# A fused transformer kernel: transposes in halves of 64 rows, wider evacuations, a shorter Newton iteration, and work moved between engines

### What does this kernel compute?

```python
DEPTH, HEADS, DIM_HEAD, WINDOW = 6, 16, 64, 32

def attn_layer(x, Wqkv, qs, ksc, Wo):
    q, k, v = jnp.split(x @ Wqkv, 3, -1)          # 3 x 1024 columns
    q, k, v = (sh(q), sh(k), sh(v))               # 16 heads of 64
    q = l2norm(q) * qs
    k = l2norm(k) * ksc
    q = q * cos * scale + rotate_half(q) * sin * scale
    inv = 1.0 / scale
    k = k * cos * inv + rotate_half(k) * sin * inv
    out = local_attention(q, k, v)                # softmax over 64 slots
    return out @ Wo

for i in range(DEPTH):
    x = attn_layer(shift_tokens(x), ...) + x
    x = ffn_layer(shift_tokens(x), ...) + x
return layernorm(x + ...)
```

### What was edited?

- Transposes by halves: each 128x128 transpose of keys, queries, probabilities and outputs becomes two of 64 rows, in alternating row groups, each into its own bank; the banks come as pairs.
- Wide evacuations: what ScalarE copied bank by bank (keys, queries, probabilities, outputs, values) is one instruction over two banks; so are VectorE's normalising of the output and its sums of squares, by pairs of chunks. `sq` and `tmp` have four chunks instead of two.
- The inverse norm takes 9 dependent operations instead of 12, with another iteration; a constant factor is folded into the rotation tables.
- x lo (x less x hi) is computed on GpSimd, between the rotation adds of a tile and its multiplications by the norms, instead of on VectorE at the start of a step.
- On VectorE a step now sums the squares of the keys, rotates the queries, normalises the output, and then sums the squares of the queries; before, all four sums stood ahead of the rotation of the queries.
- On ScalarE the next tile's x hi is copied behind the wide copy of the values instead of between the two halves.
- The loop body of all engines but TensorE has four tiles instead of two.

```diff
@@ -83,9 +83,9 @@
         diag_lo = sb("diag_lo", [P, N], F32R)
-        sq = sb("sq", [P, 2, CW])
+        sq = sb("sq", [P, QC, CW])
         rt = sb("rt", [P, 2, QC, CW])
-        tmp = sb("tmp", [P, 2, CW])
+        tmp = sb("tmp", [P, QC, CW])
         ss = sb("ss", [P, QC, 8])
...
@@ -128,8 +128,8 @@
 
-        bank = [ctx.enter_context(nc.psum_tensor(f"bank{i}", [P, CW], F32)) for i in range(8)]
-        pu, pt, ps, px = bank[0:2], bank[2:4], bank[4:6], bank[6:8]
+        pu, pt, ps, px = (ctx.enter_context(nc.psum_tensor(f"p{name}", [P, 2, CW], F32)) for name in ("u", "t", "s", "x"))
+        bank = [two[:, i, :] for two in (pu, pt, ps, px) for i in range(2)]
 
...
@@ -271,9 +276,13 @@
             with eng.Fori(1, B) as b:
-                with eng.Fori(0, NT // 2) as h:
-                    for j in range(2):
-                        attend("loop", j, l * TPL + b * NT + h * 2, l, b, h)
+                if short:
+                    with eng.Fori(0, NT // 2) as h:
+                        for j in range(2):
+                            attend("loop", j, l * TPL + b * NT + h * 2, l, b, h)
+                else:
+                    for j in range(NT):
+                        attend("loop", j, l * TPL + b * NT, l, b, 0)
             n = l * B
@@ -360,7 +369,7 @@
 
-                sp.wait_ge(v_evac, 2 * t + 2)
+                sp.wait_ge(v_evac, t + 1)
                 for dst, src in value_copies(q):
@@ -411,6 +420,13 @@
 
+            def split_x(slot, t, l, pos):
+
+                at = slice(slot * P, (slot + 1) * P)
+                pool.wait_ge(xt_ready, t + l + 1)
+                pool.tensor_tensor(x_lo[:, at], xs_all[:, bass.ds(pos, P)], x_hi[:, at].bitcast(F32), ALU.subtract)\
+                    .then_inc(x_split, 1)
+
             def attention_step(part, j, t0, l, b, h):
@@ -418,7 +434,8 @@
                         pool.wait_ge(u_read, t * QC + c + 1)
-                        pool.tensor_tensor(r, r, tmp[:, c % 2, :], ALU.add).then_inc(rope_done, 1)
+                        pool.tensor_tensor(r, r, tmp[:, c, :], ALU.add).then_inc(rope_done, 1)
+                    split_x(1 - j % 2, t + 1, l, next_tile(j, b))
                     pool.wait_ge(newton, (t + 1) * NEWTON)
@@ -464,12 +481,14 @@
             def meet(l, n):
+                split_x(0, l * TPL + TPL, l + 1, 0)
                 tables(l + 1)
                 attention_step("first", 0, l * TPL + TPL, l + 1, 0, 0)
 
             tables(0)
             for c in range(UC):
                 split(0, c)
+            split_x(0, 0, 0, 0)
             layers(pool, attention_step, ffn_step, meet, split)
@@ -556,31 +575,31 @@
                 if heads[0] == 0:
-                    pe.wait_ge(qk_evac, t * QC + QC)
+                    pe.wait_ge(qk_evac, t * 2 + 2)
                     if part != "first" or j > 0:
                         pe.wait_ge(exp_done, t * 2)
                     for par in range(2):
-                        nc.tensor.matmul(ps[par][:, :], idb[:, :],
+                        nc.tensor.matmul(ps[:, par, :], idb[:, :],
                                          band[:, bass.ds(start, 1), :].to_broadcast([P, PAIRS, SLOTS]),
                                          start=True, stop=False)
                 for c in heads:
                     for i in range(WPT):
                         for par in range(2):
                             row = HALF * par
-                            mm = nc.tensor.matmul(ps[par][w * i:w * i + w, c * SLOTS:(c + 1) * SLOTS],
+                            mm = nc.tensor.matmul(ps[w * i:w * i + w, par, c * SLOTS:(c + 1) * SLOTS],
                                                   qT[row:row + DH, j % 2, c, w * i:w * i + w],
                                                   keys(row, c, j % 2 * P + w * i),
                                                   start=False, stop=(c == PAIRS - 1))
                 if heads[-1] == PAIRS - 1:
                     mm.then_inc(s_done, 1)
 
-            def three_terms(bank_, j, c, done):
+            def three_terms(g, j, c, done):
                 at = slice(j % 2 * P, (j % 2 + 1) * P)
                 hi, lo = x_hi[:, at], x_lo[:, at]
                 w_h, w_l = w_hi[:, c * CW:(c + 1) * CW], w_lo[:, c * CW:(c + 1) * CW]
-                nc.tensor.matmul(bank_[:, :], lo, w_h, start=True, stop=False)
-                nc.tensor.matmul(bank_[:, :], hi, w_l, start=False, stop=False)
-                nc.tensor.matmul(bank_[:, :], hi, w_h, start=False, stop=True).then_inc(done, 1)
+                nc.tensor.matmul(pu[:, g, :], lo, w_h, start=True, stop=False)
+                nc.tensor.matmul(pu[:, g, :], hi, w_l, start=False, stop=False)
+                nc.tensor.matmul(pu[:, g, :], hi, w_h, start=False, stop=True).then_inc(done, 1)
 
@@ -589,43 +608,44 @@
                     elif part != "first" or j > 1:
-                        pe.wait_ge(v_evac, t * 2 - 3 + c)
-                    three_terms(pu[c % 2], j, c, u_done)
+                        pe.wait_ge(v_evac, t - 1)
+                    three_terms(c % 2, j, c, u_done)
 
             def project_values(j, t, turned_next):
 
                 for g in range(2):
                     pe.wait_ge(u_read, (t + int(turned_next)) * QC + 3 + g)
-                    three_terms(pu[g], j, QC + g, vu_done)
+                    three_terms(g, j, QC + g, vu_done)
+
+            def transpose_halves(pair, tile_of, done):
+
+                for i in range(8):
+                    for g in range(2):
+                        rows = slice(g * HALF, (g + 1) * HALF)
+                        mm = nc.tensor.transpose(pair[:, g, i * HALF:(i + 1) * HALF], tile_of(i, rows), idn[rows, rows])
+                mm.then_inc(done, 1)
 
             def turn(j, t, part, cs):
 
-                for c in cs:
-                    pe.wait_ge(norm_done, t * QC + c + 1)
-                    if c >= 2:
-                        pe.wait_ge(qk_evac, t * QC + c - 1)
-                    elif part != "first":
-                        pe.wait_ge(ot_evac, (t - 2) * 2 - (1 - c))
-                    for i in range(4):
-                        mm = nc.tensor.transpose(pt[c % 2][:, i * P:(i + 1) * P],
-                                                 rt[:, j % 2, c, i * P:(i + 1) * P], idn[:, :])
-                    mm.then_inc(tr_done, 1)
+                if cs[0] == 2:
+                    pe.wait_ge(qk_evac, t * 2 + 1)
+                elif part != "first":
+                    pe.wait_ge(ot_evac, t - 2)
+                pe.wait_ge(norm_done, t * QC + cs[-1] + 1)
+                apart(pe)
+                transpose_halves(pt, lambda i, rows: rt[rows, j % 2, cs[0] + i // 4, i % 4 * P:(i % 4 + 1) * P], tr_done)
 
             def turn_probabilities(j, t, part):
                 pe.wait_ge(exp_done, t * 2 + 2)
                 if part != "first":
-                    pe.wait_ge(on_done, t * 2)
-                for g in range(2):
-                    for i in range(4):
-                        c = 4 * g + i
-                        mm = nc.tensor.transpose(px[g][:, i * P:(i + 1) * P],
-                                                 pr[:, j % 2, c, :, :].rearrange("p a s -> p (a s)"), idn[:, :])
-                    mm.then_inc(pt_done, 1)
+                    pe.wait_ge(on_done, t)
+                apart(pe)
+                transpose_halves(px, lambda i, rows: pr[rows, j % 2, i, :, :].rearrange("p a s -> p (a s)"), pt_done)
 
             def apply(j, t, pair, after_output, heads):
 
                 if heads[0] == 0:
-                    pe.wait_ge(pt_evac, t * 2 + 2)
+                    pe.wait_ge(pt_evac, t + 1)
                     if after_output:
...
@@ -646,21 +666,19 @@
                 if after_turn:
-                    pe.wait_ge(qk_evac, (t + 2) * QC + QC)
-                for g in range(2):
-                    pe.wait_ge(on_done, t * 2 + g + 1)
-                    for i in range(4):
-                        mm = nc.tensor.transpose(pt[g][:, i * P:(i + 1) * P],
-                                                 o[:, g, 2 * i:2 * i + 2, :].rearrange("p a d -> p (a d)"), idn[:, :])
-                    mm.then_inc(ot_done, 1)
+                    pe.wait_ge(qk_evac, (t + 2) * 2 + 2)
+                pe.wait_ge(on_done, t + 1)
+                apart(pe)
+                transpose_halves(pt, lambda i, rows: o[rows, i // 4, i % 4 * 2:i % 4 * 2 + 2, :].rearrange("p a d -> p (a d)"),
+                                 ot_done)
 
             def project_output(j, t, after_turn):
 
-                pe.wait_ge(ot_evac, t * 2 + 2)
+                pe.wait_ge(ot_evac, t + 1)
                 if after_turn:
-                    pe.wait_ge(pt_evac, t * 2 + 4)
+                    pe.wait_ge(pt_evac, t + 2)
                 for c in range(PAIRS):
-                    mm = nc.tensor.matmul(px[0][:, 0:P], wo_s[:, c, :], oT[:, j % 2, c, :],
+                    mm = nc.tensor.matmul(px[:, 0, 0:P], wo_s[:, c, :], oT[:, j % 2, c, :],
```

(195 more changed lines are left out.)

2 lines of the change are left out of this document (1 added, 1 removed).

### What did one profiled run look like?

One profiled execution on the slowest core, in us unless ns is written; L12 is line 12 of the kernel. 1 busy time (PEld: TensorE's weight loads), 2 busy tenths in 40 slices (PEclk: granted clock), 3 DMA queues, 4 the chain that ended last, 5 costly groups with the idle time before them and its releaser, 6 DMA issues. The chain is left out here.

```text
span 3782.5 us, 168005 instructions
## 1 busy us (share of the span) xinstructions
PE 3308.6 (87%) x64464; PEld 2545.8 (67%) x64464; DVE 2982.3 (79%) x6906; ACT 2631.0 (70%) x9425; POOL 2097.7 (55%) x1958
## 2 busy tenths in 40 slices
PE   7599998889999979999888999997999998999986
PEld 4477777567777657777657777765777765777774
DVE  4688887688888578888668888758888857888866
ACT  4477777377777557777647777746777755888863
POOL 1455555665555555555465555555555556555643
PEclk9799999999999999999999999999999999999998
DMA  1011111011111111111102111201111111111110
GB/s 62 18 51 50 50 50 51 31 52 50 50 50 50 42 38 52 50 50 50 59 16 53 50 50 50 56 25 50 50 50 50 50 50 32 51 50 53 53 37 22
DMA packets 109797, 175.28 MB, mean 46 GB/s; under 512 B 26160, under 2 KB 32432, under 8 KB 108848
## 3 DMA queue, kind: packets, MB, share of 16 engines
q1 hardware_dynamic: 109616, 172.88, 16.8%
HBM read 19.69 MB, written 2.10 MB: 6 GB/s over the span
## 5 line engine op out<-in xcount | busy, mean ns | idle before, releaser
L421 POOL TENSOR_TENSOR rt<-rt,tmp 128x512 f32<-128x512 f32 x768 | 971.7, 1286 | 736.4 <-DVE tmp L1033 736.0
L426 POOL TENSOR_TENSOR rt<-rt,rn 128x512 f32<-128x512 f32 x768 | 786.4, 1053 | 526.4 <-DVE rn L1062 526.4
L839 ACT ACTIVATE pr<-bank,mx 128x64 f32<-128x64 f32 x3072 | 913.7, 335 | 9.9 <-DVE mx L1068 9.8
L581 PE MATMUL bank<-w_hi,x_lo 128*128 128x512 f32 x1152 | 536.4, 466 | 321.1 <-DVE tmp L1033 208.4
L830 ACT ACTIVATE sq<-bank 128x512 f32<-128x512 f32 x768 | 451.7, 600 | 375.6 <-PE bank L583 303.6
L839 ACT ACTIVATION_READ_ACCUMULATOR pr<-bank,mx 128x1 f32 x3072 | 704.2, 230 | 0.0
L1032 DVE TENSOR_TENSOR rt<-bank,tab 128x512 f32<-128x512 f32 x768 | 526.8, 686 | 200.3 <-ACT sq L830 189.5
L581 PEld LDWEIGHTS bank<-w_hi,x_lo 128*128 128x128 f32 x1152 | 219.5, 191 | 499.1 <-DVE tmp L1033 332.9
L1033 DVE TENSOR_TENSOR tmp<-bank,tab 128x512 f32<-128x512 f32 x768 | 522.4, 680 | 0.0
L1042 DVE TENSOR_REDUCE ss<-sq 128x8 f32<-128x512 f32 x768 | 490.8, 680 | 33.4 <-ACT sq L830 15.4
L583 PE MATMUL bank<-w_hi,x_hi 128*128 128x512 f32 x1152 | 461.3, 400 | 0.0
(11 more groups left out here) (129 smaller groups left out, 6365.2 us busy)
## 6 DMA issues: line engine op xcount, KB each, us to landing
vw<-v SPq DMA_DIRECT2D x768, 64.0 KB
vw<-v SPq DMA_DIRECT2D x384, 128.0 KB
vwx<-v SPq DMA_DIRECT2D x384, 128.0 KB
w_in<-wqkv SPq DMA_DIRECT2D x6, 1536.0 KB, 6.1
wo_s<-wo SPq DMA_DIRECT2D x6, 512.0 KB, 7.3
out<-x SPq DMA_DIRECT2D x8, 256.0 KB, 2.3
w_s<-w SPq DMA_DIRECT2D x6, 341.0 KB, 3.0
w_s<-w SPq DMA_DIRECT2D x6, 192.0 KB, 2.8
```

Of the source, the lines that this page charges most:

```text
L421: pool.tensor_tensor(r, r, tmp[:, c % 2, :], ALU.add).then_inc(rope_done, 1)
L426: pool.tensor_tensor(r, r, per_head(rn[:, j % 2, c, :]), ALU.mult).then_inc(norm_done, 1)
L581: nc.tensor.matmul(bank_[:, :], lo, w_h, start=True, stop=False)
L839: e = act.activation(pr[:, j % 2, c, par, :], ps[par][:, c * SLOTS:(c + 1) * SLOTS], ACT.Exp, bias=mx[:, j % 2, par, c:c + 1], accum_out=r ...
```

### How long did it take before?

| | before |
|---|---|
| median of 3 runs | 3786.34 us (3783.44 to 3792.15) |
| profiled execution, time / span | 3784.48 us / 3782.5 us |
| mean granted TensorE clock | 0.981 |
| busy in the span: TensorE matmul, VectorE, ScalarE, GpSimd | 3308.6, 2982.3, 2631.0, 2097.7 us |
| busy in 100 us of the attention loop (1000 to 1100): same engines | 90.45, 86.53, 78.50, 59.04 us |
| TensorE weight loads in the same 100 us | 72.38 us |
| granted clock in the same 100 us | 1.00 |

### What happened to the run time?

The kernel now needs 10.0% less time.

The kernel after takes 3407.24 us (median of 4 runs, 3402.39 to 3415.14); the kernel before, beside it, 3788.64 us. The ratio is 0.8996 (95% interval 0.8976 to 0.9017), a gain of 381 us, where 306 us was predicted. The time lies inside the stated range of 3370 to 3600 us.

A forecast was written before the change was run, and what follows sets the result against it. TensorE was taken to lead the attention loop: 1.4 us from transposes plus 0.7 us from waits less 0.3 us given back, 1.8 us a step over 168 steps, 302 us, giving 3480 us, range 3370 to 3600.

The forecast's parts named there:

- TensorE leads the loop: Attention loop: TensorE, busy 90.5 us of 100 (14.1 us of a step), sets the time; VectorE follows with 13.5 us.
- The transposes: TensorE, 32 a step: as 64 halves they take 2.8 us or less instead of 4.2 us, 1.2 to 1.6 us saved.
- 0.3 us a step given back: Attention step: 0.3 us taken off the sum of 1.4 us from transposes and 0.7 us from waits.
- The waits: Attention step: value projections start earlier as sums no longer all precede query rotations; about 0.7 us a step from waits.
- VectorE's 1.8 us of saved work: VectorE's step loses x lo (0.81 us), three Newton operations (0.58 us) and the fixed part of three instructions (0.4 us).
- one wait of 1.1 us: TensorE's wait each step for VectorE to finish reading the projection banks, 1.1 us, expected to shorten.
- the ring: Projection, square, rotation on two banks: a faster TensorE meets it, and part of its gain turns into waiting.
- Fill, drain and feed-forward change by under 10 us: Outside the attention loop: fill, drain and feed-forward stages change by under 10 us.
- The feared side: TensorE transposes: half loads don't overlap, 130 ns each; transposes double to 8.3 us a step, about 4360 us; slower 0.05.

### Why was the prediction right in its total and wrong in its cause?

**Main cause.** The kernel got faster because VectorE's in-order line of work stopped holding up the two PSUM banks into which TensorE projects. Before, x lo stood at the head of VectorE's step, behind the inverse norms of the tile before, and four sums of squares stood ahead of the rotations that free the banks. Moving just these two things in the kernel before (x lo to GpSimd, the queries' sums to the end) brought it from 3783 to 3576 us, 207 of the 381 us. In the kernel after, putting back the order of the sums cost 247 us, putting x lo back 195 us, and x lo with three small operations of 0.19 us 390 us. These figures include some clock: about 30 us with the order put back, and about 110 us with x lo and the small operations, came by estimate with steps in which TensorE's granted clock fell (50 and 62 of 162 steps, 0.6 and 1.8 us longer each). The costs of parts undone in the kernel after add up to more than the gain (247 + 390 + 73 us for whole transposes = 710 us), so they can't be read as shares of it: any one delay brings the others' waits back.

**"TensorE leads the loop" was wrong.** The prediction read it from TensorE's being busy 90.5 of 100 us against VectorE's 86.5. But the waits listed for the loop before formed a circle: in 200 us TensorE waited 14.1 us for VectorE to free a bank and 4.5 us for x lo, ScalarE 18.6 us for TensorE's projections, and VectorE 11.3 us for ScalarE's squares (0.9 us in every step). With no engine at 100%, the share of busy time didn't name the bound. What shows it is the kernel before with half transposes alone: TensorE's busy time fell from 180.4 to 167.8 us in 200, its waits for VectorE grew by 12.7 us, and the kernel took 20 us more.

**The transposes: duration right, worth wrong.** Expected were 1.2 to 1.6 us less of TensorE a step, because two halves in different row groups would overlap as the score matmuls do. The timeline has 16 halves in 0.71 us against 8 whole ones in 1.04 us, so 1.3 us a step. The Trainium skill, TensorE: Matmul & The Clock Gate, "The mechanism", says that weight loads overlap matmuls in flight only where the row group differs. The 16 half loads of a run passed in 0.58 us, 36 ns each, within the 0.71 us of their matmuls, which fits; but row group and size changed together, so no run here shows which of them made the pair shorter. For this the prediction booked 1.4 us a step, 235 us, less 0.3 us a step given back. The halves were worth nothing alone, and 73 us as the last of the parts: with whole transposes the kernel after took 3480 us, and TensorE was then busy 199.4 of 200 us. Only behind the other parts is TensorE the bound.

**The waits: mis-sized term.** Of shorter waits the prediction expected 0.7 us a step, about 118 us. All parts but the half transposes brought 307 us together (3787 to 3480 us, whole transposes in both), and two moves on VectorE's line alone 207 us, 1.1 us a step. The prediction counted VectorE's 1.8 us of saved work as if it mattered only through one wait of 1.1 us, where VectorE's line was a part of the ring. So the step fell by 2.3 us, not 1.8: one term too large, another too small, and the total 73 us off. That the total still lay in the stated range is in good part luck, as the two errors are of opposite sign.

**"Fill, drain and feed-forward change by under 10 us" was wrong.** From the last x hi copy of a layer's attention to the first of the next, before took 100.5 us and after 109.8 us on average, 46 us in five such gaps, and the stretch behind the last loop is 11 us longer. The granted clock (the third number from the right) points to the reason. These are the 48 us behind the first layer's loop in before, in after, and in after with whole transposes:

```profile
633.50:681.50 48.00, 41.87 (x849) 33.28 (x848) 21.05 (x50) 26.55 (x94) 18.01 (x24) 1.00 0.26 82
```

```profile
558.90:606.90 48.00, 34.73 (x884) 27.61 (x863) 16.01 (x36) 22.23 (x79) 14.17 (x18) 0.86 0.16 42
```

```profile
578.80:626.80 48.00, 39.45 (x807) 31.76 (x796) 18.68 (x42) 25.08 (x84) 16.75 (x21) 1.00 0.26 82
```

In after TensorE runs at its lower level (1.2 of 2.4 GHz) for part of the drain: 92 us in all in the 48 us behind each of the six loops, against 3 us before and none with whole transposes. As an estimate, 92 us at half speed cost up to 46 us. The kernel after beside the same kernel with whole transposes agrees with this: the halves shorten the six loops by 124 us (2683 to 2559 us) and lengthen what lies behind them by 49 us (7.8 us in each of five gaps, 109.8 against 102.0 us, and 10 us at the end). So the half transposes gain in the loop and give back in the drain, where TensorE waits for the other engines and now has less to fill its time. All five kernels run with half transposes had 39 to 92 us at the lower level in these drains, the three with whole ones 3 us or none. In the kernel before with half transposes alone it was 39 us and gaps of 104.0 us; this and a step that got no shorter explain its 20 us.

**The feared side did not come.** The prediction's way to a slower kernel was that the two halves of a transpose would each take a whole one's 130 ns, for about 4360 us; a pair of halves took 89 ns.

Not tried by themselves: the wide instructions, the four `tmp` and `sq` buffers, the later x hi copy and the four-tile bodies. With the shorter Newton iteration they make up the 96 us between the kernel before with the two moves (3576 us) and the kernel after with whole transposes (3480 us). How these divide stays open; three Newton operations were worth 195 us, a part of it clock, where x lo was on VectorE, and their worth with x lo on GpSimd was not measured.

### What carries over to other kernels?

When no engine is near 100% busy, follow the waits before ranking engines: if A waits for B, B for C and C for A, what counts is the serial length round the circle, and work saved on the busiest engine can be worth nothing (here 1.3 us less TensorE work a step, and a kernel 20 us slower). First move out of an in-order engine's line whatever another engine's next piece waits for, and put work that nobody waits for behind the instruction that frees a shared bank; that costs no work and gave half of this gain. Saving TensorE time pays once its windows line shows it busy all the time, and then the fill and drain stretches are to be looked at again for their granted clock. When a part is put back to price it, its granted clock is to be compared too: a delay can cost its own length and, on top, time at the lower clock (here about 110 of 390 us, by estimate).

### What did the runs show of the hardware?

- x lo, 128x128 from two SBUF operands, took from 0.28 to 1.17 us on VectorE. The source view of its line with x lo back on VectorE beside three more small operations (min/median/max in ns):

```profile
L1026 DVE TENSOR_TENSOR x_lo<-xs_all,x_hi x192: 285/1165/1174, 133.0 to 3624.3; 128x128 fp32r<-128x128 f32 x192
```

  There it started at 414.69 us, and GpSimd's multiplications, each of about 1.03 us, had started at 414.67 us:

```profile
414.67 4.10 POOL L442 TENSOR_TENSOR rt<-rt,rn 128x512 f32<-128x512 f32 x4 [3.90 <-DVE nt L1072]
```

  A start 20 ns behind a GpSimd instruction of 1.03 us, and a length of about that plus 0.14 us, look like waiting for that instruction to end. The Trainium skill, GPSIMD Engine Reference, "Specifications", has GpSimd's SBUF interfaces shared with VectorE, with contention for VectorE instructions in a 2-port perf mode or with two SBUF inputs; x lo has two, which agrees. On GpSimd x lo took 0.43 us in the mean. In the kernel after, the first small operation of the inverse norm, which has one SBUF input, is stretched in the same way behind x lo on GpSimd, to 0.47 us where it took 0.17 us in the kernel before:

```profile
413.98 0.45 POOL L427 TENSOR_TENSOR x_lo<-xs_all,x_hi 128x128 fp32r<-128x128 f32 x1 [1.14 <-ACT x_hi L842]
414.00 0.47 DVE L1057 TENSOR_SCALAR ss<-ss 128x32 f32<-128x32 f32 x1
```

- Two transposes of 64 rows in different row groups and banks went through in 89 ns a pair (0.71 us for eight pairs), a whole one in 130 ns (1.04 us for eight).
- One instruction of 1024 columns took 1.21 us (sum, from SBUF) and 1.22 us (normalising, from two PSUM banks) on VectorE against 2 x 0.68 us, and on ScalarE 1.02 to 1.16 us from two banks against 2 x 0.59 to 0.65 us: one instruction less saves about 0.15 us on VectorE and 0.14 to 0.23 us on ScalarE.
- In the drain of after the granted clock fell at about 570 us; in the 4 us before, TensorE had been busy 2.23 us. The windows view of TensorE alone:

```profile
566.00:570.00 4.00, 2.23 (x109) 1.00 0.03 6
570.00:574.00 4.00, 2.79 (x7) 0.53 0.00 0
574.00:578.00 4.00, 4.00 (x92) 0.62 0.33 84
578.00:582.00 4.00, 3.16 (x94) 1.00 0.47 121
```
